# Feature sums on VectorE, a reordered tail, and output products one step later in a two-layer graph attention kernel

### Which function is being tuned?

```
h = relu(layernorm(x))                                  # layer 0
q, k, v = h Wq' + bq, h Wk' + bk, h Wv' + bv            # 4 heads of 64
s = clip(q k' / 8, -10, 10); s = where(adj == 0, -10, s)
ctx = sum over chunks c of softmax(s over the 256 keys of c) v_c
x = x + layernorm(ctx Wo' + bo + h) * gamma + beta
h2 = relu(layernorm(x))                                 # layer 1
Wh = h2 W;  e = leakyrelu(Wh a1 (row) + Wh a2 (column), 0.2)
x = x + elu(softmax(where(adj > 0, e, -9e15)) Wh)       # a row with no edge gets the mean of Wh
```

### What does the change do?

- The output products of a block (`Y`) start one step later; the residual add and its statistics follow at steps 3 and 5 in place of 2 and 4, and the roots stand at the head of GpSimd's step in place of its end. All of these but `T` are now two steps apart for the halves of a block; `E` is at step 5 in place of 4.
- Eight masks in place of four are made before the loop; the tables of the rest change, and GpSimd waits for a mask after its pair sum at even steps.
- Bias and shift are added in halves.
- The column sum of Wh over all nodes is no longer a product of ones with each tile of Wh (16 tiles): VectorE sums h2 over the nodes, and one product of that sum with the weights follows.
- In the tail, VectorE adds the last numerators to `chunks` before the last output products; TensorE and ScalarE take their work in another order; both stores of x1 are issued ahead of a store of `er`.
- At the start, TensorE's ten products that compute nothing use `ones` and don't wait for the identity matrix, and the scaling of the query weights comes after the statistics of the second block.

```diff
-def sum_values(pe, held, tiles):
-    for jt in tiles:
-        mm = pe.matmul(held.bank[:, 0:F], held.ones[:, :], held.hT[:, jt // TI, ...], start=(jt == 0), stop=(jt == NT - 1))
+def sum_values(pe, held, feature_sums, waug):
+    for kc in range(KC):
+        mm = pe.matmul(held.bank[:, 0:F], feature_sums[:, kc, 0:P], waug[:, kc, 0:F], start=(kc == 0), stop=(kc == KC - 1))
...
-FIRST_MASKS = 4
-FIRST_BOUNDS = (0, 1, 3, 4, 4)
-MASKS = ((2, 0, 1, 1, 0, 1, 0, 1), (0, 1, 0, 1, 0, 1, 0, 1), (1, 1, 0, 1, 0, 1, 0, 1),
-         (0, 1, 0, 0, 0, 1, 0, 1), (0, 1, 0, 1, 0, 1, 0, 1), (0, 1, 0, 0, 0, 1, 0, 1), (0, 1, 1, 1, 0, 0, 0, 0))
+SUM_STEP = 5
+FIRST_MASKS = 8
+AFTER_K = ((), (2, 3), (5,), (7,))
+AFTER_V = ((0, 1), (4,), (6,), ())
+MASKS = ((0, 1, 0, 1, 0, 1, 0, 1), (1, 0, 0, 1, 0, 1, 0, 1), (1, 0, 0, 1, 0, 1, 0, 1),
+         (1, 0, 1, 0, 1, 0, 0, 0), (1, 1, 0, 1, 0, 1, 0, 1), (1, 0, 1, 0, 1, 0, 0, 0), (1, 0, 0, 0, 0, 0, 0, 0))
-SPACED = {"Y": 2, "residual": 2, "root": 2, "normalise": 2}        # others: 1
-AFTER = {"Y": 1, "residual": 2, "root": 3, "normalise": 4, "gain": 5, "add_x": 6, "statistics": 7, "root1": 8, "h2": 9, "T": 10}
+SPACED = {"T": 1}                                                  # others: 2
+AFTER = {"Y": 2, "residual": 3, "root": 4, "normalise": 4, "gain": 5, "add_x": 6, "statistics": 7, "root1": 8, "h2": 8, "T": 10}
...
-        if it % 2 and it >= 5 and c == 4:
+        if it % 2 and it >= 5 and c == 5:
             return ("E", it // 2 - 2, 0)
...
+            store_x1(NI - 1)
             store_er(NI - 2)
...
-            pe.wait_ge(x_var, 2)
-            keep_busy(pe, held, ps_n[:, 1, :], 10)
+            pe.wait_ge(ones_set, 1)
+            for _ in range(10):
+                pe.matmul(ps_n[:, 1, 0:P], held.ones[:, :], held.ones[:, :], start=True, stop=True)
+            pe.wait_ge(ident_in, 16)
...
-            for b in range(2):
-                pe.wait_ge(added, (NIT0 - 1) * ADDS + 3 + b)
-                last_y(chunks[:, b, :], b, 0)
-            pe.wait_ge(scaled, 2 * (NG0 - 1) + 1)
-            for b in range(2):
-                last_y(num_slot(NG0 - 1, b), b, 0, last=(b == 1))
-            for b in range(2):
-                last_y(chunks[:, b, :], b, 1)
+            for hv in range(2):
+                pe.wait_ge(late, hv + 1)
+                for b in range(2):
+                    last_y(chunks[:, b, :], b, hv, last=(b == 1))
             pe.wait_ge(*emptied(side_uses[-1]))
             turn_h2(n, 0, ps_p)
...
+            def add_last(hv):
+                w = slice(hv * 2 * P, (hv + 1) * 2 * P)
+                first = (2 * NG0 - 2) % NS
+                dve.wait_ge(scaled, 2 * (NG0 - 1) + hv + 1)
+                dve.wait_ge(added, (NIT0 - 1) * ADDS + 4)
+                dve.tensor_tensor(chunks[:, :, w], chunks[:, :, w], num[:, first:first + 2, w], ALU.add).then_inc(late, 1)
+            def sum_features(n, w, into):
+                dve.tensor_reduce(hsum[:, :, into], h2T(n)[:, :, w], AX.X, ALU.add).then_inc(h_summed, 1)
...
             moments_x(2, TI, x0_in[1])
-            dve.wait_ge(wq_in, 16)
-            dve.tensor_scalar(wqT[:, :, :], wqT[:, :, :], DH ** -0.5 / SPAN, None, ALU.mult).then_inc(wq_scaled, 1)
             dve.wait_ge(x_nb, 2)
...
             moments_x(1 * TI, 2 * TI, x_in[1])
+            dve.wait_ge(wq_in, 16)
+            dve.tensor_scalar(wqT[:, :, :], wqT[:, :, :], DH ** -0.5 / SPAN, None, ALU.mult).then_inc(wq_scaled, 1)
...
+                    if it % 2 == 0 and it >= 4 and c == SUM_STEP:
+                        dve.wait_ge(turn_saved, it - 2)
+                        sum_features(it // 2 - 2, slice(0, IB), it // 2 - 2)
...
+            for hv in range(2):
+                add_last(hv)
             add_x(n - 1, 0)
...
             statistics(1, n, 1)
+            dve.wait_ge(turn_saved, 2 * n)
+            sum_features(n - 1, slice(0, IB), n - 1)
+            for hv in range(2):
+                dve.wait_ge(turn_saved, 2 * n + hv + 1)
+                sum_features(n, slice(hv * 2 * P, (hv + 1) * 2 * P), n + hv)
+            dve.wait_ge(h_summed, NI + 1)
+            dve.tensor_reduce(htotal[:, :], hsum[:, :, :], AX.X, ALU.add).then_inc(h_total, 1)
+            dve.wait_ge(h_total, 1)
+            for kc in range(KC):
+                dve.tensor_scalar(feature_sums[:, kc, 0:P], held.ones[:, :], htotal[:, kc:kc + 1], None, ALU.mult).then_inc(h_spread, 1)
...
             make_h2(n, 0)                       # ScalarE's tail, n = NI - 2
             save_turn(n, 0, ps_p)
-            for t in (0, 1):
-                save_wh(n, t, ps_n[:, t, :])
+            save_wh(n, 0, ps_n[:, 0, :])
             make_h2(n, 1)
+            save_wh(n, 1, ps_n[:, 1, :])
             save_turn(n, 1, ps_p)
-            for t in (2, 3):
-                save_wh(n, t, ps_n[:, t % 2, :])
-            n = NI - 1
-            make_h2(n, 0)
-            save_turn(n, 0, bank[0])
-            save_er(n - 1, ps_p)
+            save_wh(n, 2, ps_n[:, 0, :])
+            make_h2(n + 1, 0)
+            save_wh(n, 3, ps_n[:, 1, :])
+            save_turn(n + 1, 0, bank[0])
+            save_er(n, ps_p)
+            n = NI - 1
             make_h2(n, 1)
...
+                    for m, hv in due("root", it, c):      # GpSimd's step; both stood behind add_x
+                        root(0, m, hv)
+                    for m, hv in due("root1", it, c):
+                        root(1, m, hv)
                     if c % 2 == 0:
                         pair_for(step)
+                        if masks_of(step):
+                            pool.wait_ge(m01_made, masks_through(step))
```

### What does the profiler show before the change?

How to read it: one execution, slowest core, us unless ns; L and a number is a source line. 1 busy time by engine, 2 the same in 40 slices (tenths; PEclk the granted TensorE clock), 3 DMA queues, 4 the chain that set the end, 5 groups by cost and what they waited for, 6 DMA issues and landing times. The chain is left out here.

```text
span 599.9 us, 11630 instructions; the slowest of 8 cores (595.3 to 599.9 us)
## 1 busy us (share of the span) xinstructions
PE 558.3 (93%) x4594; PEld 223.6 (37%) x4594; DVE 489.2 (82%) x629; ACT 286.4 (48%) x546; POOL 290.8 (48%) x194
## 2 busy tenths in 40 slices
PE   3999999999999889997989997997999999999995
PEld 2563333333343324443333433674222333333331
DVE  4547898999977898777798676564999999999974
ACT  2434556655655757654666655446951261201202
POOL 1203387886988698686798786630000400400401
PEclk9999999999999999999999998999999999999998
DMA  8621322224220123210132001813800020030001
GB/s 216 165 75 35 107 71 76 59 71 123 72 66 24 37 86 109 68 39 20 36 126 69 1 1 28 140 37 95 137 1 1 3 61 11 2 69 3 19 19 36
DMA packets 37878, 36.18 MB, mean 60 GB/s; under 512 B 19504, under 2 KB 27568, under 8 KB 37824
## 3 DMA queue, kind: packets, MB, share of 16 engines
q1 hardware_dynamic: 37824, 35.43, 22.7%
HBM read 29.36 MB, written 4.23 MB: 56 GB/s over the span
## 5 line engine op out<-in xcount | busy, mean ns | idle before, releaser
L1082 POOL TENSOR_TENSOR pair_sum<-ex 128x1024 f32<-128x1024 f32 x62 | 146.6, 2377 | 90.6 <-DVE m L680 49.1
L700 DVE SCALAR_TENSOR_TENSOR ex<-ps_s,mask_log 128x1024 f32<-128x1024 f32 x128 | 154.7, 1210 | 40.3 <-PE ps_s L460 37.1
L924 ACT ACTIVATE ex<-ex 128x1024 f32<-128x1024 f32 x128 | 135.3, 1057 | 109.0 <-DVE ex L700 108.7
L460 PE MATMUL ps_s<-qT,kT 64*128 64x512 f32 x512 | 130.4, 624 | 2.3 <-DVE ex L700 1.8
L1324 PE MATMUL ps_n<-pr,hT 128*32 128x512 f32 x1024 | 122.6, 597 | 1.2 <-DVE pr L1401 1.2
L475 PE MATMUL ps_n<-ex,vt 128*32 128x512 f32 x1024 | 123.2, 599 | 0.5 <-ACT num L932 0.5
L1401 DVE SCALAR_TENSOR_TENSOR pr<-rho,tau,m 128x2048 f32<-128x2048 f32 x48 | 112.3, 2394 | 0.0
L1563 POOL TENSOR_TENSOR fill<-whall,einv 128x512 f32<-128x512 f32 x8 | 20.4, 2564 | 157.7 <-DVE einv L1420 157.7
L460 PEld LDWEIGHTS ps_s<-qT,kT 64*128 64x128 f32 x512 | 43.9, 187 | 65.3 <-issue 52.1
L1335 PE MATMUL ps_d<-pr,vrep 128*32 128x512 f32 x480 | 61.6, 592 | 0.0
L475 PEld LDWEIGHTS ps_n<-ex,vt 128*32 128x32 f32 x1024 | 26.8, 109 | 87.5 <-issue 71.7
(11 more groups left out here) (157 smaller groups left out, 551.9 us busy)
## 6 DMA issues: line engine op xcount, KB each, us to landing
adjt<-in_adjT SPq DMA_DIRECT2D x32, 512.0 KB, 4.0
kT<-s_er SPq DMA_DIRECT2D x1, 2048.0 KB, 16.8
xo<-s_x SPq DMA_DIRECT2D x4, 512.0 KB, 10.7
out<-eb SPq DMA_DIRECT2D x8, 256.0 KB, 2.6
ctx<-chunks SPq DMA_DIRECT2D x14, 128.0 KB, 2.3
ex<-in_x SPq DMA_DIRECT2D x3, 512.0 KB, 9.2
xin<-in_x SPq DMA_DIRECT2D x3, 512.0 KB, 5.5
s_x<-y SPq DMA_DIRECT2D x3, 512.0 KB, 3.8
```

The lines of the kernel that those rows point to most:

```text
L460: mm = pe.matmul(ps_s[:, t, h, :], kT[half(h), it % 2, jt * P:(jt + 1) * P], qT[half(h), it % 2, :], start=True, stop=True)
L700: dve.scalar_tensor_tensor(out=ex[:, g % EXS, t, :, :], in0=ps_s[:, t, :, :], scalar=-LIM / SPAN, in1=mask_log[:, it // KC % 2, c * TPC + ...
L924: nc.scalar.activation(e, e, ACT.Exp, scale=SPAN).then_inc(probs, 1)
L1082: nc.gpsimd.tensor_tensor(pair_sum[:, u % PSS], ex[:, 2 * G % EXS, k], ex[:, (2 * G + 1) % EXS, k], ALU.add).then_inc(summed, 1)
```

### What were the times without the change?

| what | value |
| --- | --- |
| time, median of 3 runs | 602.43 us (600.94 to 622.49) |
| profiled execution: its own time, span of its slowest core | 601.64 us, 599.9 us |
| spans of the 8 cores | 595.3 to 599.9 us |
| TensorE busy | 558.3 us (93%) |
| VectorE busy | 489.2 us (82%) |
| GpSimd, ScalarE busy | 290.8 us, 286.4 us (48% each) |

### What was expected?

The prediction took TensorE, idling in the layer-0 loop for VectorE's scaling and residual add, to hold the kernel; 6 us (loop) + 2 (start) + 3 (behind the loop) = 11 off 602.4 gives 591 us, range 584 to 599.

### Faster or slower?

The kernel now needs 2.6% less time.

The changed kernel takes 585.29 us (median of 4 runs, 584.75 to 586.80) against 601.92 us before: ratio 0.9739, 95% interval 0.9712 to 0.9765. One of the four runs before fell into a slower state of the chip (622.49 us; the median with it is 602.17 us), and the times here leave out such runs of every kernel. By the medians the change is worth 16.6 us, by the interval 14 to 17 us.

A forecast was written before the change was run, and what follows sets the result against it.

The forecast's parts named there:

- the sum of 11 us: Whole kernel: 6 us in the loop, 2 at the start and 3 behind the loop, off 602.4 us, giving 591.
- TensorE idles in the loop for VectorE's scaling and residual: Layer-0 loop: sums wait 11.5 us for scaled numerators, transposes 4.6 us for the residual add, both in VectorE's program order.
- about 6 of these 16 us come back: Layer-0 loop: moving the residual add behind the scaling regains about 6 us; moved masks take some of the residuals' place.
- TensorE starts about 2 us earlier: Ahead of the loop: VectorE's 3.51 us wait for query weights comes later, so TensorE starts about 2 us earlier.
- the maximum of layer 1's terms comes about 3 us earlier: Behind the loop: reordered ScalarE queue and shorter TensorE work bring the maximum, at 411.51 before, about 3 us earlier.
- The rival for a slower kernel: Loop: some twelve roots at GpSimd's step head each hold sums up over a microsecond; about 606 us; slower given 0.04.

### Why the prediction held its range and missed its sum

The main cause of the 16.6 us: in the steps that carry output products, VectorE no longer meets other work ahead of the scaling that TensorE's sums wait for, and the masks stand where GpSimd's pair sums don't come late for them. TensorE's idle time in the loop fell from 20.55 to 6.05 us and the loop from 334.2 to 317.4 us. The new steps and the new masks, put into the kernel before together, account for 11.3 us of that (loop 322.9 us).

That the sum of 11 us came near 16.6 us is in part luck: it gave the loop 6 us in place of 16.75 us, and start and tail 5 us in place of nothing, so two errors offset each other. Of the three outcomes it held the one that came, faster by over 2%, for less likely (0.42) than a change within 2% (0.54).

- **That TensorE idles in the loop for VectorE's scaling and residual, 11.5 and 4.6 us: right.** These two waits went down to 1.8 and 0.7 us.
- **That about 6 of these 16 us come back, as the moved masks take the place of some of the residuals: this step failed, by its size.** 13.6 us came back, and the loop became 16.75 us shorter, with about 2 us of the rest in shorter busy time, part of it a stretch of half clock that vanished with its wait. A mask in an even step is not a residual in an even step: once the product stands behind that step's scores in place of ahead of them, VectorE has its scores early and the step has room for a mask (sums at 192.84 us right behind a scaling that ended at 192.70).
- **What the forecast left out is that the parts need each other.** With the new step tables (`AFTER`, `SPACED`) alone the kernel took 599.6 us, with the new masks alone 607.6 us, against 601.3 us before, and with both 593.5 us against 601.8 us. Alone, the new steps put the residual where old masks stand, and pair sums come late (5.1 us of waits). Alone, the new masks stand behind the old residual, and five waits of TensorE of 1.43 to 1.45 us grow to 2.6 us; its idle time grew by only 1.0 us with that, and 5.2 of the 6.3 us that the loop lost came from half clock behind such waits. With the masks of two iterations put back to odd steps in the changed kernel it took 591.9 us, with 6.6 in place of 1.5 us of waits for pair sums.
- **Bias and shift, which the sum left out, are the likeliest source of 5.4 us of the loop.** The change adds them in halves and the shift one to two steps later. With the new steps and masks but these additions as before, the loop took 322.9 us: GpSimd's whole shift of 2.37 us, and a pair sum behind it, ran beside a mask, whose two instructions took 4.4 us. Within the loop that run differs from the change in these additions and in VectorE's feature sums of two blocks, which only add work. They were not put back by themselves in the changed kernel, and length and place were not told apart. The first mask instruction ended 0.55 us behind the end of the shift and the second 0.56 us behind that of the pair sum, and each takes 0.69 us when undisturbed. The Trainium skill, page "SBUF — State Buffer", section "Who interferes with whom", says that VectorE and GpSimd share a pair of ports as an exclusive lock: a VectorE instruction in a two-port mode and one of GpSimd don't overlap, and whichever issues second is blocked until the first is through. The trace fits that; no row shows the mode of the mask.
- **That TensorE starts about 2 us earlier, with the scaling of the query weights put later: failed.** The first scores came at 45.5 to 48.5 us before and at 45.8 to 48.4 us after. VectorE did make its two tiles of h sooner (7.11 against 10.91 us), but TensorE then stood 2.94 us for the second block, whose statistics waited 3.59 us for their data, until 11.95 us, against 12.08 us before.
- **That the maximum of layer 1's terms comes about 3 us earlier, by a reordered ScalarE and less work on TensorE in the tail: failed.** On the slowest core it came 28.9 us behind the tail's start before and 29.0 us after, and block 3's first h2, moved ahead in ScalarE's queue, 20.7 in place of 19.8 us. Work did leave TensorE, and from the first addition of the tail's norms to the maximum it is 21.0 in place of 25.8 us. But that addition now starts 8.0 in place of 3.1 us behind the tail's start: it stands in VectorE's program behind the new additions of the last numerators, and these wait 3.63 us for an addition that GpSimd makes behind the last shift and gain. TensorE's last products wait for them too, 3.83 us, and then the clock stood at half from about 371 to 378 us. The new steps themselves lengthen the old tail from 31.9 to 34.5 us. Taking the wait partly away by another order on GpSimd gave no time (586.4 us), since the moved shift then ran beside VectorE's additions; what else bounds the tail stays open.
- **The rival for a slower kernel, roots at the head of GpSimd's step holding the pair sums up: it didn't come.** TensorE waits 1.5 us for pair sums in the loop, as before.

### What carries over to other kernels?

When several engines each run their program in order, a wait is a place in a schedule, and removing one can hand the time to the next one in line: here one reordering of VectorE removed 8.6 us of waits and made the kernel 3.0 us shorter. Lay out a whole period of all engines at once, so that each step holds one kind of extra work on each, and judge such edits together: of the two halves of this change, one gave 1.7 us alone and the other cost 6.3 us. Look at the clock before blaming a wait for its own length: most of those 6.3 us came from the half clock behind it. Keep a second engine's long instructions away from the first engine's critical one, by their place or by their length.

### What did the runs show of the hardware?

- Masks (128x1024 int32 to fp8 or int8) take 0.68 to 0.69 us on VectorE as a median, and up to 2.85 us when a GpSimd addition runs beside them; two additions of VectorE, 1.29 us together, took 3.34 us beside a GpSimd addition.
- After single waits of 1.99 to 2.29 us in an otherwise busy loop TensorE's granted clock fell to 0.50, the level of 1.2 GHz, for 3 to 4 us, in some places and not in others: of the two equal waits of 2.29 us before the change, only the one in iteration 7 was followed by it, and of two waits of 2.00 and 1.99 us with masks put back to odd steps only the second.
